# VectorE instead of GpSimd makes the low parts of ten weight matrices inside the first batch's attention groups

## What was changed

Ten of the matrices (3, 6, 7, 10, 11, 14, 15, 16, 17, 18) get their low parts from VectorE instead of GpSimd; they are counted on a semaphore of their own. With g the group from 0 to 3, VectorE makes that of matrix 4g+3 and, where it is one of the ten, that of 4g+4 behind the rotations and strikes of head 1, that of 4g+5 behind those of head 2, and that of 4g+6 at the group's end, ahead of the additions that read the output projection. That gives two matrices in each of the first three groups (one at head 1, one at the end) and four in the last (15 and 16 at head 1, 17 at head 2, 18 at the end). ScalarE's casts stay where they were.

```diff
--- before.py
+++ after.py
@@ -134,6 +134,16 @@
 def place(n):
 
     return ORDER.index(n)
+
+
+def on_vector(m):
+
+    return m >= len(AHEAD) and 3 <= ORDER[m] < 19
+
+
+def split_count(u):
+
+    return sum(on_vector(x // 2) == on_vector(u // 2) for x in range(u + 1))
 
 
 def split_slot(m):
@@ -304,6 +314,7 @@
         s_ws = [sem(f"ws_in{i}") for i in range(2)]
         s_wh = sem("wh")
         s_split = sem("split")
+        s_vsplit = sem("vector_split")
         s_wst = [sem(f"w_stored{i}") for i in range(4)]
         s_wld = [sem(f"w_in{i}") for i in range(4)]
         s_xs = sem("xs")
@@ -346,6 +357,9 @@
         s_fint = sem("tile_fin")
         s_out = sem("out")
 
+        def wait_split(engine, u):
+            engine.wait_ge(s_vsplit if on_vector(u // 2) else s_split, split_count(u))
+
         block = ctx.enter_context(nc.Block())
 
         @block.sync
@@ -355,12 +369,12 @@
                 st_, i = matrix(ORDER[m])
                 dst = raw if m < len(AHEAD) else ws
                 if u >= 2:
-                    sp.wait_ge(s_split, u - 1)
+                    wait_split(sp, u - 2)
                 sp.dma_start(dst[:, hf, :], dram["wset"][st_, i, :, hf * HALF:(hf + 1) * HALF]).then_inc(s_ws[hf], 16)
 
             def store_split(m):
                 st_, i = matrix(ORDER[m])
-                sp.wait_ge(s_split, 2 * m + 2)
+                wait_split(sp, 2 * m + 1)
                 sp.dma_start(w_d[st_, i], w2[:, split_slot(m), :, :, :].bitcast(F32)).then_inc(s_wst[split_slot(m)], 16)
 
             def load_chain(q):
@@ -544,7 +558,7 @@
                 tt(sh[:, a, :], sh[:, a, :], rope[:, 1, :], ALU.mult).then_inc(s_rs, 1)
 
             def weight_lo(n, halves=range(2)):
-                if n >= MATS:
+                if n >= MATS or on_vector(place(n)):
                     return
                 m = place(n)
                 slot = split_slot(m)
@@ -968,6 +982,15 @@
                 dve.wait_ge(s_QK, 8 * G + 8 + 2 * hh + 2)
                 v.tensor_scalar(sh[64:128, 1, :], ps[0:64, PJ + 2 * (hh % 2) + 1, :], vec[0:64, c0:c0 + 1], None,
                                 ALU.add).then_inc(s_half_sh, 1)
+
+            def weight_lo(n):
+                m = place(n)
+                if on_vector(m):
+                    for hf in range(2):
+                        dve.wait_ge(s_wh, 2 * m + hf + 1)
+                        v.tensor_tensor(wl[:, split_slot(m), 2 * hf:2 * hf + 2, :].rearrange("p c n -> p (c n)"), ws[:, hf, :],
+                                        wh[:, split_slot(m), 2 * hf:2 * hf + 2, :].rearrange("p c n -> p (c n)"),
+                                        ALU.subtract).then_inc(s_vsplit, 1)
 
             def maxima(n):
                 for t in range(TC):
@@ -1206,6 +1229,10 @@
                             sums(4 * k + g, BETWEEN)
                         elif hh < 3:
                             search(k, AFTER[hh])
+                        if b == 0 and 1 <= hh <= 2:
+                            if hh == 1:
+                                weight_lo(4 * g + 3)
+                            weight_lo(4 * g + 3 + hh)
                         if g == 0 and hh == 2:
                             if b == 0:
                                 for i in range(4):
@@ -1218,6 +1245,8 @@
                         decide(k)
                     if "weighed3" in at:
                         decide(k)
+                    if b == 0:
+                        weight_lo(4 * g + 6)
                     for t in range(TC):
                         dve.wait_ge(s_O, 4 * G + t + 5)
                         v.tensor_tensor(h[:, t, :], ps[:, PJ + t, :], h[:, t, :], ALU.add).then_inc(s_Oe, 1)
@@ -1407,7 +1436,7 @@
                     if m < len(AHEAD):
                         pe.wait_ge(s_wld[SLOTS[i]], 16 * st_)
                     else:
-                        pe.wait_ge(s_split, 2 * m + 2)
+                        wait_split(pe, 2 * m + 1)
                 else:
                     pe.wait_ge(s_wld[SLOTS[i]], 16 * (LOADED[i] + (b - 1) * SETS + st_ + 1))
```

## The computation

```python
q = (h @ wq + bq).reshape(b, s, H, HD).transpose(0, 2, 1, 3)   # k and v alike
q = q * cos + _rotate_half(q) * sin                            # k alike
scores = jnp.einsum('bhqd,bhkd->bhqk', q, k) / math.sqrt(HD)
scores = jnp.where(causal[None, None], scores, jnp.finfo(jnp.float32).min)
probs = jax.nn.softmax(scores.astype(jnp.float32), axis=-1)
out = jnp.einsum('bhqk,bhkd->bhqd', probs, v)
...
return out @ wo + bo
# mixture of experts
hmid = gelu(jnp.einsum('td,edi->tei', x, we1) + be1[None])
eout = jnp.einsum('tei,eid->ted', hmid, we2) + be2[None]
# adjacency: the largest 153 of each row of 512
threshold = jax.lax.top_k(sim, k)[0][:, :, -1:]
```

## Where the time went without the edit

| | |
|---|---|
| time, median of 3 runs | 1921.48 us (1920.98 to 1924.41) |
| profiled execution, its own time | 1924.48 us |
| its span | 1922.7 us |
| TensorE (PE) busy | 1790.6 us, 93% |
| VectorE (DVE) busy | 1321.7 us, 69% |
| ScalarE (ACT) busy | 978.6 us, 51% |
| GpSimd (POOL) busy | 690.2 us, 36% |

### One profiled run, no edit

The page is one execution under the profiler, slowest core; times in us unless marked ns, Lnnn a source line. Parts: engine busy times, 40 slices in busy tenths (PEclk is TensorE's granted clock), DMA queues, the critical chain, the costliest instruction groups (busy, mean ns, idle before and its releaser), DMA issues.

```text
span 1922.7 us, 22123 instructions
## 1 busy us (share of the span) xinstructions
PE 1790.6 (93%) x7392; PEld 1287.2 (67%) x7392; DVE 1321.7 (69%) x2654; ACT 978.6 (51%) x2022; POOL 690.2 (36%) x468
## 2 busy tenths in 40 slices
PE   8897998999989999999999999999999999999798
PEld 3343465766756676777767876777767877777576
DVE  6987777878786669778776498877865363434422
ACT  5566265656654446656644455656642354444322
POOL 3667244535464423333322223423412222222122
PEclk9998998999999899999999999999999999999899
DMA  7765534253374644233254533323343442332341
GB/s 299 271 231 217 213 121 180 99 192 134 114 287 174 240 178 154 104 148 132 104 219 154 213 111 148 132 105 148 131 166 141 176 153 89 132 131 88 131 142 56
DMA packets 38273, 305.64 MB, mean 159 GB/s; under 512 B 4608, under 2 KB 4992, under 8 KB 20624
## 3 DMA queue, kind: packets, MB, share of 16 engines
q1 hardware_dynamic: 35568, 285.31, 39.7%
q10 hardware_dynamic: 2592, 18.93, 2.7%
HBM read 229.77 MB, written 74.45 MB: 158 GB/s over the span
## 4 chain that ended last, share of the span: by engine, by line
PE 58%; DVE 15%; ACT 8%; POOL 6%; DVEq 6%; issue 3%; DMA 3%; ACTq 1%; POOLq 0%; SPq 0%
PE ps L1399 12%; PE ps L1401 12%; PE ps L1400 12%; PE ps L1444 7%; PE ps L1476 5%; POOL sh L544 2%; DVE qk L960 2%; PE ps L1391 2%; DVEq L112 2%; PE ps L1541 2%; DVE PrPT L984 2%; DMA ws<-in_wset 1%; DVE m L109 1%; POOL w L554 1%; DVE nmax L976 1%
## 5 line engine op out<-in xcount | busy, mean ns | idle before, releaser
L1399 PE MATMUL ps<-xh,w 128*128 128x512 f32 x768 | 304.3, 396 | 6.3 <-ACT rc L868 2.7
L544 POOL TENSOR_TENSOR sh<-sh,rope 128x512 f32<-128x512 f32 x128 | 185.7, 1451 | 322.3 <-ACT sh L754 269.5
L1401 PE MATMUL ps<-xh,w 128*128 128x512 f32 x768 | 299.4, 390 | 0.0
L1400 PE MATMUL ps<-xl,w 128*128 128x512 f32 x768 | 299.4, 390 | 0.0
L763 ACT ACTIVATE PrPT<-ps,nmax 128x128 f32<-128x128 f32 (+3 forms) x256 | 132.5, 526 | 134.2 <-DVE nmax L976 133.1
L718 ACT ACTIVATE signs<-tk,cand,sgn 128x512 bf16<-128x512 f32 x186 | 150.6, 816 | 81.9 <-DVE cand L1015 62.9
L1399 PE MATMUL ps<-w,oh 128*128 128x512 f32 x448 | 182.8, 408 | 5.6 <-POOL ol L565 3.7
L1444 PE MATMUL ps<-qk 128*128 128x128 f32 (+3 forms) x512 | 172.4, 457 | 13.4 <-DVE qk L960 13.4
L1476 PE MATMUL ps<-PrPT,Vg 128*128 128x512 f32 (+3 forms) x512 | 157.6, 452 | 26.2 <-ACT PrPT L767 23.0
L560 POOL TENSOR_TENSOR ol<-of,oh 128x512 fp32r<-128x512 f32 x64 | 83.0, 1297 | 273.0 <-ACT oh L779 273.0
L1399 PEld LDWEIGHTS ps<-xh,w 128*128 128x128 f32 x768 | 144.2, 188 | 51.1 <-issue 9.9
(11 more groups left out here) (196 smaller groups left out, 3673.5 us busy)
## 6 DMA issues: line engine op xcount, KB each, us to landing
w<-w_scratch SPq DMA_DIRECT2D x78, 2048.0 KB, 7.9
w_scratch<-w SPq DMA_DIRECT2D x18, 2048.0 KB, 10.4
ws<-in_wset SPq DMA_DIRECT2D x36, 512.0 KB, 5.7
kvr_scratch<-h SPq DMA_DIRECT2D x48, 256.0 KB, 4.9
w_scratch<-w ACTq DMA_DIRECT2D x6, 2048.0 KB, 12.3
wkv<-kvr_scratch SPq DMA_DIRECT2D x16, 768.0 KB, 4.7
qk<-in_wset ACTq DMA_DIRECT2D x10, 512.0 KB, 6.2
sim_scratch<-simst SPq DMA_DIRECT2D x4, 1024.0 KB, 9.0
```

Source lines behind the costliest of these rows:

```text
L544: tt(sh[:, a, :], sh[:, a, :], rope[:, 1, :], ALU.mult).then_inc(s_rs, 1)
L1399: mm(dst, ah, bh, start=start, stop=False, skip_group_check=True)
L1400: mm(dst, ah, bl, start=False, stop=False, skip_group_check=True)
L1401: ins = mm(dst, al, bh, start=False, stop=stop, skip_group_check=True)
```

## Timing with the edit

The kernel now needs 0.9% more time.

| | before | changed |
|---|---|---|
| time, median of 6 runs | 1923.15 us (1920.98 to 1926.34) | 1939.95 us (1934.84 to 1943.40) |
| ratio, 95% interval | | 1.009 (1.0072 to 1.0108) |
| span of the profiled execution | 1922.7 us | 1940.3 us |
| VectorE busy | 1321.7 us | 1340.3 us |
| GpSimd busy | 690.2 us | 647.1 us |

A forecast was written before the change was run, and what follows sets the result against it. It took VectorE's work between rotations and maxima to bound the first batch's groups. Groups 0 to 2 at +3.5 us and the last at +7 us summed to about +10 us, hence 1931 us, range 1925 to 1938.

The forecast's parts named there:

- Bound by VectorE between rotations and maxima: First batch's groups: a head's transposes wait for VectorE, 3.06 us in the last group, so work added there lengthens the path.
- What stands at the groups' ends is free: At a group's end VectorE sits idle for 6.21 us before TensorE's output, so the matrix made there costs nothing.
- A matrix on VectorE at 2.5 us: Low part of one matrix on VectorE: about 1.24 us for a half of 128x1024, 2.5 us for the matrix.
- 1 us of relief from GpSimd at head 1: Head 1 of each group: 1 us saved with GpSimd's low parts removed, an estimate, as sine products still collide there.
- The last group, forecast at 7 us: Last group: about +5 us ahead of the maxima of head 2, plus matrix 17, together +7 us.
- the sum was 10.4 us: Last group, matrices 15 and 16: 1.24 first half, 5.7 load, 1.0 cast, 2.5 two halves, +10.4 us before head 2's maxima.
- The relief was 4.8 us instead of 5.5: Last group: normalisations relieved of GpSimd's low parts save 4.5 us at head 2 and 1 us at head 1.
- Matrix 17, forecast at 2 us: Last group, ahead of head 3: matrix 17 adds 2.5 us less some 0.5 us of slack.
- Groups 0 to 2, forecast at 3.5 us together: First three groups, head 1: 2.2 us of shown work less 1 us of relief, three times, +3.5 us.
- The experts' stage unchanged: Stage behind the groups: starts later by as much as the groups lose, about 10 us, and stays the same.

## Looking back

### Why the prediction missed by seven microseconds

The cause of the measured 16.8 us is the work that VectorE now does between the rotations at head 1 and the maxima of head 2: with only the four matrices at the groups' ends on VectorE the kernel took 1921.53 us, 0.8 over the kernel before, which took 1920.68 beside it. It costs in two ways of about the same size. In the last group, 8.5 us longer in the profiled executions, the change makes a wait of its own. VectorE is asked for matrix 16 directly behind matrix 15, while both go through one raw buffer, so VectorE stood through the load (5.93 us from issue to landing for the second half) and ScalarE's cast (1.05 us); TensorE's wait ahead of the transposes of head 2 grew from 3.06 to 11.65 us. With matrix 15 made one head earlier and nothing else changed, the group took 81.5 us instead of 89.0, and the kernel 11.3 us over the one before. In the first three groups, 8.4 us longer together, it is the one matrix at head 1, through a longer wait of TensorE and its slower clock behind it: with those three matrices back on GpSimd these groups took 1.7, 3.4 and 3.5 us less, and the kernel 9.1 us over the one before. By these medians the two edits give back 5.5 and 7.7 of the 16.8 us; for the other 3.6, which is about as much as the interval of the 16.8 to either side, no run names a cause.

Point by point:

- **Bound by VectorE between rotations and maxima: right.** What stands at the groups' ends is free, as forecast from the 6.21 us of idle time there: the run with only those four matrices on VectorE shows it.
- **A matrix on VectorE at 2.5 us, with 1 us of relief from GpSimd at head 1: both too small, and the difference right by luck.** A pair of halves took 2.36 us at the groups' ends, but some 4.35 us at head 1, where GpSimd's sums of products ran at the same time. In the same stretch one of these sums took 2.28 us instead of 1.30. The Trainium skill, SBUF — State Buffer, section "Who interferes with whom", has it that a VectorE instruction with two inputs in SBUF contends with a GpSimd one that reads SBUF; the trace agrees, 1.23 us for a half alone and 2.1 to 2.3 beside operations of GpSimd. The relief was larger too: in the third group VectorE ended the rotations of head 1 1.5 us sooner after the group's start, and a decision behind the maxima took 0.16 us instead of 1.14, some 3 us in all. So TensorE came to the transposes of head 2 later by 0.7, 0.7 and 1.4 us in the first three groups, where 1.2 was forecast for each.
- **The last group, forecast at 7 us, lost 8.5: the mechanism right, its terms off both ways.** From the start of matrix 15 to the end of 16 the sum was 10.4 us; it was 12.6 (545.32 to 557.95), mostly because matrix 15 took 4.34 us instead of 2.5 and the second half's load starts only when it is over. The relief was 4.8 us instead of 5.5: 0.8 at head 1, and 4.0 instead of 4.5 at head 2, where two pairs of normalisations took 2.4 us instead of 5.9. That makes 7.8 us at the transposes of head 2, where about 5 was forecast. Matrix 17, forecast at 2 us, cost nothing up to the transposes of head 3 (14.4 us from those of head 2, 14.5 before); TensorE's wait for ScalarE's copies behind them grew by 0.7 us. The total came closer than its terms.
- **Groups 0 to 2, forecast at 3.5 us together, lost 8.4: this is the step that failed.** It counted 2.2 us of work less 1 us of relief in each group, and took TensorE's instructions to last as long as before. The delay of the transposes of head 2 was no larger than that, 2.8 us over the three groups. But behind the wait of 3.63 us TensorE was granted 0.50 of its clock for some microseconds, the level of 1.2 GHz, and in the third group eight matmuls that had taken 2.40 us took 4.19. From the transposes to the next head's scores this added 2.15 us in that group and as much in the second. With one half of the matrix at head 2 instead, the wait was about 2 us, the clock in windows of 4 us 0.73 to 0.84 instead of down to 0.50, and the groups took 79.0 and 77.5 us, 0.3 and 0.6 over those before. The Trainium skill, TensorE: Matmul & The Clock Gate, section "HAM oscillation — how this bites in real kernels", describes how a wait of TensorE between two bursts of matmuls makes the next burst start at the low clock. The trace shows this at head 2 of both middle groups; not every wait did it, as the clock stayed at 1.00 behind one of 2.31 us in the third group before the change.
- **Some 1.7 us of the 8.4 are not shown to be the change's.** A slow stretch at head 3, behind a wait of 2.31 us, stood in one of the middle groups before the change and in both in the run with the first three groups' matrices back on GpSimd; the changed kernel had it in both.
- **The experts' stage unchanged: right,** 428.2 and 428.3 us.

Left open is why the first group, with the same wait of 3.6 us at head 2, lost only 0.1 us in the profiled execution. It had a slow stretch from 321 to 333 us before the change (a clock of 0.72, 0.50 and 0.50) and milder ones after (0.85 and 0.72 behind the wait, 0.91 and 0.66 at head 3); the run with its matrix back on GpSimd took 77.1 us there, so the matrix cost 1.7 us when the two are compared. How such stretches come and go from one execution to the next was not measured.

### What to carry to other kernels

Work moved to an engine that others wait for costs nothing where that engine itself is waiting, and its full time, stretched by what runs beside it (4.35 us here instead of 2.36), where it isn't: look at the stretch, not at the engine's busy share. When two pieces of moved work pass through one buffer, put more than the load and the cast between them, or the engine that frees the buffer becomes the one that waits for it. And where TensorE's waits grow, count with a slower clock for the matmuls behind the wait (here 4.19 us for eight that had taken 2.40).

### What the runs showed of the hardware

- Two-input subtractions of 128x1024 on VectorE and 128x512 sums on GpSimd slow each other: 2.1 to 2.3 us against 1.23 for the one, 2.28 against 1.27 to 1.30 for the other.
- TensorE's clock fell after waits of quite different length: to 0.50 after 3.63 us in both middle groups, to 0.85 and 0.72 after one of 3.59 us in the first, to 0.73 and 0.84 after one of 2.03 us, to 0.60 and back to 0.97 within 8 us after one of 3.36 us (last group, matrix 15 one head earlier), and not at all after one of 2.31 us in the third group before the change, though the same wait was followed by a slow stretch in others.
